# A two-layer graph network over an 8192 x 8192 matrix: every second use of a chunk of A is loaded from DRAM again

### What is the reference?

```python
def _L0_gnn_ref(x, A, W1, b1, W2, b2):
    h = jax.nn.relu(jnp.matmul(A, jnp.matmul(x, W1)) + b1)
    h = jax.nn.relu(jnp.matmul(A, jnp.matmul(h, W2)) + b2)
    return h
x = _layernorm(x + _L0_gnn_ref(x, adj, W1, b1, W2, b2), axis=-1)
# x: 8192 x 128, adj: 8192 x 8192, W1, W2: 128 x 128, all float32
```

### What does the change do?

The number of columns that are kept becomes zero in every phase. The dictionaries `keeps` and `rereads` are then empty: the first uses go to ring slots in place of `z_place`, and the second uses, which had no load, are loaded through the ring like any other chunk. The order of chunks and all arithmetic stay.

```diff
 def columns_kept(phase, blocks):
-    return sum(GROUP * (phase + 1) <= kept_column(0, c, blocks) for c in range(GROUP))
+    return 0
```

### What did one profiled run look like?

The page is one execution under the profiler, slowest core; times in us unless marked ns, Lnnn a source line. Parts: engine busy times, 40 slices in busy tenths (PEclk is TensorE's granted clock), DMA queues, the critical chain, the costliest instruction groups (busy, mean ns, idle before and its releaser), DMA issues.

```text
span 1527.8 us, 20447 instructions
## 1 busy us (share of the span) xinstructions
PE 1461.7 (96%) x6464; PEld 1186.2 (78%) x6464; DVE 1091.3 (71%) x1144; ACT 889.5 (58%) x929; POOL 24.4 (2%) x20
## 2 busy tenths in 40 slices
PE   8988999999999999999999999999999999999875
PEld 6766777877788878888888888888888888887664
DVE  5867677777777767676766667667666567667998
ACT  5656566565556556555555555555555455446776
POOL 0000000000000000000000000000000000000122
PEclk9999999999999999999999999999999999999998
DMA  9987878787878787878878878768868778898874
GB/s 315 321 289 258 287 266 293 250 285 261 271 255 285 251 284 234 282 242 277 286 244 279 274 248 283 262 233 276 265 233 268 251 249 278 292 327 303 289 242 145
DMA packets 116560, 410.00 MB, mean 268 GB/s; under 512 B 13200, under 2 KB 13584, under 8 KB 116496
## 3 DMA queue, kind: packets, MB, share of 16 engines
q1 hardware_dynamic: 116496, 409.19, 79.5%
HBM read 404.95 MB, written 4.19 MB: 268 GB/s over the span
## 4 chain that ended last, share of the span: by engine, by line
PE 62%; DMA 18%; DVE 9%; ACT 7%; issue 2%; SPq 1%; ACTq 0%; DVEq 0%
DMA a_raw<-a_t 16%; PE one L651 8%; PE one L654 8%; PE one L653 8%; DVE a_lo L502 7%; PE again L651 6%; PE again L654 6%; PE again L653 6%; PE two L654 6%; PE two L653 6%; PE two L651 6%; ACT a_hi L409 6%; DMA z_place<-a_t 2%; ACT result L429 1%; PE small L671 1%
## 5 line engine op out<-in xcount | busy, mean ns | idle before, releaser
L502 DVE TENSOR_TENSOR a_lo<-a_raw,a_hi 128x1024 fp32r<-128x1024 f32 x692 | 847.4, 1226 | 382.7 <-ACT a_hi L409 363.0
L409 ACT CAST a_hi<-a_raw 128x1024 fp32r<-128x1024 f32 x692 | 728.1, 1052 | 554.0 <-DMA a_raw<-a_t 277.8
L651 PE MATMUL one<-a_hi,y_lo 128*128 128x512 f32 x1024 | 408.1, 399 | 21.4 <-DVE a_lo L502 19.6
L653 PE MATMUL one<-a_hi,y_hi 128*128 128x512 f32 x1024 | 399.7, 390 | 0.0
L654 PE MATMUL one<-a_lo,y_hi 128*128 128x512 f32 x1024 | 399.6, 390 | 0.0
L651 PEld LDWEIGHTS one<-a_hi,y_lo 128*128 128x128 f32 x1024 | 192.4, 188 | 83.0 <-DVE a_lo L502 38.3
L651 PE MATMUL again<-a_hi,z_lo 128*128 128x512 f32 x576 | 228.8, 397 | 22.9 <-DVE a_lo L502 21.2
L653 PE MATMUL again<-a_hi,z_hi 128*128 128x512 f32 x576 | 225.9, 392 | 0.0
L654 PE MATMUL again<-a_lo,z_hi 128*128 128x512 f32 x576 | 225.7, 392 | 0.0
L654 PEld LDWEIGHTS one<-a_lo,y_hi 128*128 128x128 f32 x1024 | 192.5, 188 | 41.0
L653 PEld LDWEIGHTS one<-a_hi,y_hi 128*128 128x128 f32 x1024 | 192.7, 188 | 36.8
(11 more groups left out here) (39 smaller groups left out, 377.1 us busy)
## 6 DMA issues: line engine op xcount, KB each, us to landing
a_raw<-a_t SPq DMA_DIRECT2D x692, 512.0 KB, 4.5
z_place<-a_t SPq DMA_DIRECT2D x40, 512.0 KB, 4.8
y_place<-a_t SPq DMA_DIRECT2D x24, 512.0 KB, 5.1
side<-x_t SPq DMA_DIRECT2D x16, 256.0 KB, 5.9
x_again<-x_t SPq DMA_DIRECT2D x16, 256.0 KB, 5.3
out<-result SPq DMA_DIRECT2D x16, 256.0 KB, 4.8
w_sb<-w SPq DMA_DIRECT2D x2, 64.0 KB, 2.9
id_sb<-ident SPq DMA_DIRECT2D x1, 64.0 KB, 3.9
```

Source lines behind the costliest of these rows:

```text
L409: nc.scalar.copy(a_hi[:, n % RING, :, :], place).then_inc(a_hi_made, 1)
L502: nc.vector.tensor_tensor(a_lo[:, n % RING, :, :], place, a_hi[:, n % RING, :, :], ALU.subtract).then_inc(a_lo_made, 1)
L651: nc.tensor.matmul(total, lo[:, kb, k:k + P], a_hi[:, slot, t, :], start=begins_here and t == 0, stop=False)
L653: nc.tensor.matmul(total, hi[:, kb, k:k + P], a_hi[:, slot, t, :], start=False, stop=False)
```

### How long did it take before?

| | |
|---|---|
| median of 3 runs | 1532.72 us (1531.98 to 1532.88) |
| span of the profiled execution | 1527.8 us |
| TensorE (PE) busy | 1461.7 us, 96%, 6464 matmuls |
| VectorE (DVE) busy | 1091.3 us, 71% |
| ScalarE (ACT) busy | 889.5 us, 58% |
| DMA | 410.00 MB, mean 268 GB/s; the main queue 79.5% of 16 engines' span |
| chain of waits that ended last | PE 62%, DMA 18%, DVE 9%, ACT 7% |

### Did it help?

Run time went up by 0.64%.

The changed kernel took 1542.61 us (median of 4, 1539.20 to 1545.05) against 1532.80 us (1531.98 to 1533.35): a ratio of 1.0064, 95% interval 1.0047 to 1.0080, so 7.2 to 12.3 us slower. HBM reads went from 404.95 to 425.92 MB, which is 40 x 512 KB.

What follows compares the result with a forecast made beforehand. Light chunks were taken as bound by loads, fused ones by TensorE. Added time of 4 us in phase 1, 3 in phase 2, 2 in phase 3 and 1 in phases 4 to 6 made 10 us on 1532.7: 1542 us, 1535 to 1552.

Steps and rivals of the forecast that it cites:

- A load takes 1.58 us, and DMA becomes the bound in phase 1: Phase 1 rows: 512 KB loads at 332 GB/s rise from 51 to 57 us, against 54 us of TensorE.
- Phase 1, forecast at 4 us: Rows of phase 1, about 59 us each before, were each to grow by 2 us, 4 us in all.
- Phases 2 and 3, forecast at 3 and 2 us: Rows there were to grow by 1.5 us each in phase 2 and 1 us each in phase 3.
- Phases 4 to 6, forecast at 1 us: The added loads in phases 4 to 6 were to cost 1 us together.
- The ring absorbs nearly all of it, since DMA has idle time: Rival: DMA share, 0.79 to 0.82 where loads are added, can reach 0.93; about 1534 us, no change, chance 0.11.

### Why was the prediction right?

The forecast was 1542 us (1535 to 1552), slower; measured were 1542.61 us, 9.8 us over the time before. The phases that it named, 1 to 3, are those that grew. But the reason behind the largest term, that the DMA rate becomes the bound, failed, and that the sum came out within 1 us is partly luck. The lengths of phases below are times between the marks at which VectorE makes `h1` of a phase's last row, from one trace of each kernel.

- **The main cause is the round trip of a ring slot, not the bytes.** A chunk that is kept on chip needs no load, so its turn of the slot is free and the next loads start up to four chunks earlier. Loaded through the ring, it takes a full trip: in the chain of waits of phase 1 a slot needed 7.4 us from load to load (4.6 to 5.3 us to land, 1.05 us of rounding on ScalarE, 1.24 us of subtraction on VectorE, the rest signals and issue), so four slots gave a chunk every 1.86 us, against 1.36 us of TensorE for a light chunk. The slots turned as slowly before the change (7.6 us), when 32 of the 36 chunks of a row took a trip. With the same 40 loads added, but into places outside the ring, the kernel was only 1.7 us slower than before (-0.3 to 3.8). With no load added, but the next loads held back as if the slot had been used, it was 7.1 us slower (4.4 to 9.7).
- **"A load takes 1.58 us, and DMA becomes the bound in phase 1" failed.** The price was taken at 332 GB/s, from 10 to 66 us, where loads of x run beside the ring. In phase 1 the changed kernel moved 285 and 293 GB/s, and its two rows took 66.9 and 63.9 us, while 36 loads at 1.58 us would be 57 us. The trace of the kernel before had a nearer price: from 66 to 122 us, in light chunks only, it moved 291 GB/s, which is 512 KB (524,288 bytes) in 1.80 us; the prediction did not use that stretch. At this price 36 loads are 65 us, near the measured rows, so the rows' time alone does not tell a DMA limit from a slot limit. The loads outside the ring do: with them the same engines reached 307 GB/s from 132 to 195 us, against 283, so the rate was not the bound.
- **Phase 1, forecast at 4 us, was mis-sized:** it grew by 7.5 us between the marks of the two traces, and with only its own eight second uses loaded again (those of the chunks kept in phase 0) the timed kernel was 5.5 us slower (3.2 to 8.0). The forecast put a row at 59 us before the change and added 2 us; the rows took 61.6 us in the mean before and 65.4 us after.
- **Phases 2 and 3, forecast at 3 and 2 us, came out near:** 2.6 and 1.8 us by the marks. That they grew by the slot's trip is not shown for them alone: with the loads added outside the ring they grew by 1.8 and 1.2 us, with the loads held back by 2.6 and 1.5 us, and two traces of the same code differ by up to 0.9 us there.
- **Phases 4 to 6, forecast at 1 us, cost nothing:** 0.2 us by the marks, since TensorE was busy almost without a gap there in both traces (705 of 706 us from 554 to 1260 us), in a part of the plan where fused chunks of 2.71 us stand between the light ones. With loads added there alone the kernel took 1530.92 us, 1.2 to 4.3 us less than before; why it was faster stays open.
- **The sum was right by luck in part.** Phase 1 was 3.5 us too low. Against that, phases 4 to 6 cost 0.8 us less than forecast, phases 2 and 3 together 0.6 us less, phase 0 ended 0.7 us earlier and the stretch behind phase 6 was some 1.7 us shorter. The last two were not forecast, and single traces vary by as much.
- **"The ring absorbs nearly all of it, since DMA has idle time" was the strongest way to miss,** and it shows what was confused: DMA did have idle time (a share of 0.86 to 0.88 in phases 1 and 2 after), and the loads did fit when they had a place to go. The ring could not absorb them because a slot can't be asked for its next load until its last chunk has been subtracted. Idle DMA without a free slot was of no use here.

No run changed the number of slots, so that the trip is to be divided by four is worked out from the code and the traces, not tested by itself. Nor does a run show what sets the landing time, the longest part of the trip.

The Trainium skill, in the page "SBUF — State Buffer", section "The DMA setup-cost knee", says that each transfer pays about 2 us that don't scale with its bytes, and fits a transfer as 2 us plus its bytes at 436 GB/s; for 512 KB that gives an estimate of 3.2 us. The traces agree that much of a landing doesn't come from bytes (the 64 KB loads of the weights took 2.9 to 3.1 us in the median, that of the identity, as large, 3.9 to 5.2 us), but a 512 KB load beside others of the ring landed in 4.5 to 4.6 us, and that measured time is the one that the slot's trip is made of.

### What carries over to other kernels?

Price a streamed chunk by its slot's whole turn (landing, each pass until the slot is released, the signal back) divided by the number of slots, and compare that with the compute per chunk; the DMA rate gives only a lower bound. A chunk held on chip is worth what it gives the loads behind it in lead, so the same buffer paid here in stages with little compute per load and was worth nothing where compute per load was long. To tell lead from bytes, add the bytes without taking a slot, and hold the loads back without adding bytes.

### What did the runs show of the hardware?

With the 40 second uses loaded into places of their own, and not through the ring, the same engines moved 307 GB/s and not 283 from 132 to 195 us, and the median landing in those places was 5.6 us, against 4.8 us when only the first uses were loaded there. Their busy share hardly showed it: 0.88 against 0.86. A high share thus did not mean that the rate was at its limit. The kernel before varied from 1527.23 to 1538.16 us in 31 executions on one chip, a spread as large as the effect under study, so only timed comparisons with an interval could settle it.
